# Four graph layers in one kernel: source rows found by a search on TensorE, the dense stream cut into two halves and no longer prepared in the first gather stage

## The diff under test

- The copy of x into T2 in gather 0, its extra column and the scatter of new rows in apply 0 are gone. T2 has 2 EP rows: the slots, and one row for each edge's own source.
- In gather 0 a search finds the slot of each source: `dst` is laid out as 128 blocks of 196; the source numbers are spread over the partitions by a matmul, compared with the block heads, and 12 bf16 matmuls per chunk fetch the block that each source falls in; DVE (`count`) and ACT (`side`) count in it. The indices follow at the end of the stage.
- The dense stream is cut into a first half (x to x3, stored in T3) and a second half (x3 loaded again, to out). Per stage (gather 0, apply 0, gather 1, apply 1, gather 2, relations, gather 3) the first half takes 0, 49, 49, 49, 49, 3, 0 steps and the second 0, 0, 49, 49, 49, 45, 8.
- The constant row is added in each first half (`first_bias`, on POOL in apply 0, else on DVE). ACT now scales u in all stages; the product with gamma is on POOL in apply 0 and 1 and on DVE elsewhere; clip and addition of the output are one DVE instruction everywhere.
- The setup also loads `dst` in blocks and splits block steps and source numbers in three bf16 parts (not shown).

```diff
     D0 = dram("D0", (EP, F))
-    T2 = dram("T2", (EP + NDC * CH, F + 1))
...
+    STAGES = ("a0", "c0", "a1", "c1", "a2", "r", "a3")
+    FIRST_STEPS = dict(zip(STAGES, (0, 49, 49, 49, 49, 3, 0)))
+    SECOND_STEPS = dict(zip(STAGES, (0, 0, 49, 49, 49, 45, 8)))
+    BY_POOL = {"a0": (), "c0": ("c0", "xb", "g2", "xh"), "a1": ("xb", "xh"), "c1": ("xb", "g2", "xh"),
+               "a2": ("xb", "xh"), "r": ("xb", "xh"), "a3": ()}
+    assert sum(FIRST_STEPS.values()) == NDC + 3 and sum(SECOND_STEPS.values()) == NDC + 4
+    def steps(ph, c):
+        i = STAGES.index(ph)
+        spans = []
+        for table in (FIRST_STEPS, SECOND_STEPS):
+            begin = sum(table[p] for p in STAGES[:i])
+            spans.append(range(begin + table[ph] * c // NCH, begin + table[ph] * (c + 1) // NCH))
+        return list(itertools.zip_longest(*spans))
...
+            ok, d = at(t1, 3)
+            if ok:
+                sp.wait_ge(d_x3, d + 1)
+                sp.dma_start(T3[EP + d * CH:EP + (d + 1) * CH, :].rearrange("(p g) f -> p g f", g=G),
+                             UU[d % 4][:, :, :]).then_inc(d_x3st[d % 4], 16)
+            for lag in (0, -1) if t1 == 0 else (-1,):
+                ok, d = at(t1, lag)
+                if ok:
+                    at_least(sp, d_x3, d - 3)
+                    rows = min(CH, N - d * CH)
+                    sp.dma_start(X[d % 4][0:rows // G, :, :],
+                                 x[d * CH:d * CH + rows, :].rearrange("(p g) f -> p g f", g=G)).then_inc(d_ld[d % 4], 16)
+            for lag in (0, -1) if t2 == 0 else (-1,):
+                ok, d = at(t2, lag)
+                if ok:
+                    at_least(sp, e_xh, d - 3)
+                    sp.wait_ge(d_x3st[d % 4], (d // 4 + 1) * 16)
+                    sp.dma_start(X3[d % 4][:, :, :],
+                                 T3[EP + d * CH:EP + (d + 1) * CH, :].rearrange("(p g) f -> p g f", g=G)).then_inc(e_ld[d % 4], 16)
+    def first_bias(eng, d):
+        s = d % 4
+        eng.wait_ge(d_ld[s], (d // 4) * 16 + 16)
+        at_least(eng, d_x3st[s], (d // 4) * 16)
+        eng.tensor_tensor(UU[s][:, :, :], X[s][:, :, :], wide(c0b), ALU.add).then_inc(d_x1, 1)
+    def both_biases(eng, d):
+        eng.wait_ge(d_x1, d + 1)
+        eng.tensor_tensor(X[d % 4][:, :, :], X[d % 4][:, :, :], wide(cb2), ALU.add).then_inc(d_xb, 1)
+    def times_gamma(eng, d):
+        u = UU[d % 4][:, :, :]
+        eng.wait_ge(d_v, d + 1)
+        eng.tensor_tensor(u, u, wide(g2b), ALU.mult).then_inc(d_t, 1)
+    def plus_h(eng, d):
+        eng.wait_ge(e_u3, d + 1)
+        at_least(eng, e_ost[d % 3], (d // 3) * 16)
+        eng.tensor_tensor(O[d % 3][:, :, :], X3[d % 4][:, :, :], U3[d % 2][:, :, :], ALU.add).then_inc(e_xh, 1)
...
+    def dense_dve_step(dve, ph, t1, t2):
+        ok0, d0 = at(t1, 0)
+        ok1, d1 = at(t1, 1)
+        ok2, d2 = at(t1, 2)
+        on0, n0 = at(t2, 0)
+        on1, n1 = at(t2, 1)
+        on3, n3 = at(t2, 3)
+        on2, n2 = at(t2, 2)
+        if ok2:
+            dve.wait_ge(d_r2, d2 + 1)
+            dve.scalar_tensor_tensor(SM["nm2"][:, d2 % 4, :], MV["u"][:, d2 % 4, :, 0], -1.0, SM["r2"][:, d2 % 4, :],
+                                     ALU.mult, ALU.mult).then_inc(d_nm2, 1)
+        if on1:
+            dve.wait_ge(e_r3, n1 + 1)
+            dve.scalar_tensor_tensor(SM["nm3"][:, n1 % 4, :], MV["3"][:, n1 % 4, :, 0], -1.0, SM["r3"][:, n1 % 4, :],
+                                     ALU.mult, ALU.mult).then_inc(e_nm3, 1)
+        if ok0 and "c0" not in BY_POOL[ph]:
+            first_bias(dve, d0)
         if ok1:
             dve.wait_ge(d_u, d1 + 1)
             for g in range(G):
...
+                last = dve.bn_stats(BN["u"][:, d1 % 2, g, :], UU[d1 % 4][:, g, :])
+            last.then_inc(d_bnu, 1)
         if ok0:
...
+            dve.wait_ge(d_x1, d0 + 1)
             for g in range(G):
...
+                last = dve.bn_stats(BN["x"][:, d0 % 2, g, :], UU[d0 % 4][:, g, :])
+            last.then_inc(d_bnx, 1)
+        if on3:
+            dve.wait_ge(e_r5, n3 + 1)
             for g in range(G):
...
+                last = dve.scalar_tensor_tensor(QF[:, g, :], QF[:, g, :], SM["r5"][:, n3 % 4, g:g + 1],
+                                                be3b[:, :], ALU.mult, ALU.add)
+            last.then_inc(e_o, 1)
+        if ok0:
+            dve.wait_ge(d_bnx, d0 + 1)
             for g in range(G):
...
+                last = dve.bn_aggr(MV["x"][:, d0 % 4, g, :], BN["x"][:, d0 % 2, g, :])
+            last.then_inc(d_mx, 1)
+        if ok1:
+            dve.wait_ge(d_bnu, d1 + 1)
+            for g in range(G):
+                last = dve.bn_aggr(MV["u"][:, d1 % 4, g, :], BN["u"][:, d1 % 2, g, :])
+            last.then_inc(d_mu, 1)
         if ok0:
+            dve.wait_ge(d_mx, d0 + 1)
+            dve.tensor_scalar(SM["nm1"][:, d0 % 4, :], MV["x"][:, d0 % 4, :, 0], -1.0, None, ALU.mult).then_inc(d_nm1, 1)
+        if ok1:
+            dve.wait_ge(d_mu, d1 + 1)
+            dve.scalar_tensor_tensor(SM["s2"][:, d1 % 4, :], MV["x"][:, d1 % 4, :, 1], EPS, MV["u"][:, d1 % 4, :, 1],
+                                     ALU.mult, ALU.add).then_inc(d_s2, 1)
+        if on3:
+            dve.wait_ge(e_o, n3 + 1)
+            dve.wait_ge(e_xh, n3 + 1)
+            dve.scalar_tensor_tensor(O[n3 % 3][:, :, :], QF, 0.0, O[n3 % 3][:, :, :], ALU.max, ALU.add).then_inc(e_out, 1)
+        if on0:
+            dve.wait_ge(e_ld[n0 % 4], (n0 // 4) * 16 + 16)
             for g in range(G):
...
+                last = dve.bn_stats(BN["3"][:, n0 % 2, g, :], X3[n0 % 4][:, g, :])
+            last.then_inc(e_bn, 1)
+        if ok2 and "xb" not in BY_POOL[ph]:
+            both_biases(dve, d2)
+        if on2 and "xh" not in BY_POOL[ph]:
+            plus_h(dve, n2)
+        if on0:
+            dve.wait_ge(e_bn, n0 + 1)
             for g in range(G):
...
+                last = dve.bn_aggr(MV["3"][:, n0 % 4, g, :], BN["3"][:, n0 % 2, g, :])
+            last.then_inc(e_m, 1)
+    def dense_dve_x3(dve, ph, c):
+        for t1, t2 in steps(ph, c):
+            ok2, d2 = at(t1, 2)
+            if ok2:
+                if "g2" not in BY_POOL[ph]:
+                    times_gamma(dve, d2)
+                dve.wait_ge(d_t, d2 + 1)
+                dve.wait_ge(d_xb, d2 + 1)
+                dve.tensor_tensor(UU[d2 % 4][:, :, :], UU[d2 % 4][:, :, :], X[d2 % 4][:, :, :], ALU.add).then_inc(d_x3, 1)
...
+    def dense_pool(pool, ph, c):
+        for t1, t2 in steps(ph, c):
+            ok0, d0 = at(t1, 0)
+            ok2, d2 = at(t1, 2)
+            on2, n2 = at(t2, 2)
+            if ok0 and "c0" in BY_POOL[ph]:
+                first_bias(pool, d0)
+            if ok2 and "xb" in BY_POOL[ph]:
+                both_biases(pool, d2)
+            if on2 and "xh" in BY_POOL[ph]:
+                plus_h(pool, n2)
+            if ok2 and "g2" in BY_POOL[ph]:
+                times_gamma(pool, d2)
...
+            if "scaled" in parts and ok2:
+                act.wait_ge(d_nm2, d2 + 1)
                 for g in range(G):
...
                         if first:
-                            for i in range(3):
-                                sp.dma_start(X[i][:, :, 0:F], x[i * CH:(i + 1) * CH, :].rearrange("(p g) f -> p g f", g=G)).then_inc(x_ld[i], 16)
-                        sync_wait(sp, x_st[3], c * 16)
-                        if last:
-                            row = (NDC - 1) * CH
-                            sp.dma_start(X[3][0:(N - row) // G, :, 0:F], x[row:N, :].rearrange("(p g) f -> p g f", g=G)).then_inc(x_ld[3], 16)
-                        else:
-                            sp.dma_start(X[3][:, :, 0:F], x[bass.ds((c * 4 + 3) * CH, CH), :].rearrange("(p g) f -> p g f", g=G)).then_inc(x_ld[3], 16)
-                        for i in range(4):
-                            sync_wait(sp, x_add, c * 4 + (i + 1))
-                            sp.dma_start(T2[bass.ds((c * 4 + i) * CH + EP, CH), :].rearrange("(p g) f -> p (g f)", g=G),
-                                         X[i][:, :, :].rearrange("p g f -> p (g f)")).then_inc(x_st[i], 16)
+                            source_row(0)
+                        if not last:
+                            source_row(c + 1)
                         sync_wait(sp, d_ldr[b], (q + 1) * 64)
                         sp.dma_start(D0[bass.ds(c * CH, CH), :].rearrange("(g p) f -> p g f", p=P), DR[b][:, :, :]).then_inc(st_d0[b], 16)
-                        if not last:
-                            for i in range(3):
-                                sync_wait(sp, x_st[i], c * 16 + 16)
-                                sp.dma_start(X[i][:, :, 0:F], x[bass.ds((c * 4 + 4 + i) * CH, CH), :].rearrange("(p g) f -> p g f", g=G)).then_inc(x_ld[i], 16)
-                    if ph is not None:
-                        dense_sp(sp, ph, j, k)
+                        if not first:
+                            source_store(c - 1)
...
+                def reach(c):
+                    dve.wait_ge(spread_, c + 1)
```

(178 more changed lines are left out.)

520 lines of the change are left out of this document (153 added, 367 removed).

## The computation

```python
h = relu(layernorm(x)); x = x + elu(gat0(h, src, dst) + b0)              # 4 heads, softmax per destination
h = relu(layernorm(x)); x = x + attention1(h, src, dst, edge_attr)       # no bias
h = relu(layernorm(x)); x = x + layernorm(h + relations2(h, type)) * gamma2 + beta2
h = relu(layernorm(x)); x = x + relu(layernorm(gat3(h, src, dst, self loops)) * gamma3 + beta3) + h
```

## Baseline

| | before |
|---|---|
| median of 3 runs | 4007.14 us (4001.94 to 4011.14) |
| profiled execution | 3992.89 us, span 3991.1 us |
| busy | PE 2817.7 (71%), DVE 2972.5 (74%), ACT 2244.0 (56%), POOL 2538.4 (64%) |
| DMA | 741.12 MB, mean 186 GB/s |

### Its profile

The page is one execution under the profiler, slowest core; times in us unless marked ns, Lnnn a source line. Parts: engine busy times, 40 slices in busy tenths (PEclk is TensorE's granted clock), DMA queues, the critical chain, the costliest instruction groups (busy, mean ns, idle before and its releaser), DMA issues. The chain is left out here.

```text
span 3991.1 us, 48152 instructions
## 1 busy us (share of the span) xinstructions
PE 2817.7 (71%) x8712; PEld 1361.4 (34%) x8712; DVE 2972.5 (74%) x11144; ACT 2244.0 (56%) x7436; POOL 2538.4 (64%) x2318
## 2 busy tenths in 40 slices
PE   1565561554699983666677777888888599469997
PEld 1222220221244441444444443444444333134443
DVE  3444445666599986999899998999999433479997
ACT  0222220122488873999788886777777555224443
POOL 1777770566576752666677775777777477248887
PEclk7888875555799995888777778999999799689998
DMA  2999992777455553667655444555555255379996
GB/s 70 269 275 275 271 275 101 187 192 187 113 160 158 158 149 95 210 209 212 185 153 155 150 149 131 161 160 159 163 161 162 73 166 157 98 257 335 326 333 226
DMA packets 742417, 741.12 MB, mean 186 GB/s; under 512 B 98065, under 2 KB 530610, under 8 KB 742116
## 3 DMA queue, kind: packets, MB, share of 16 engines
q1 hardware_dynamic: 698212, 650.88, 53.1%
q0 software_dynamic: 43904, 87.17, 8.8%
HBM read 486.78 MB, written 254.11 MB: 186 GB/s over the span
## 5 line engine op out<-in xcount | busy, mean ns | idle before, releaser
L699 PE MATMUL Q<-WW,U3T 128*128 128x256 f32 x1568 | 503.1, 477 | 0.0
L765 POOL DMA_INDIRECT ARENA<-T,IDX x392 | 378.5, 966 | 126.2 <-issue 106.2
L589 POOL TENSOR_TENSOR X<-X,be2b 128x512 f32<-128x512 f32 x196 | 241.1, 1230 | 291.6 <-ACT UU L659 206.5
L699 PEld LDWEIGHTS Q<-WW,U3T 128*128 128x128 f32 x1568 | 351.1, 235 | 154.4 <-issue 99.8
L879 DVE TENSOR_TENSOR X<-X,c0b 128x512 f32<-128x512 f32 x196 | 136.1, 695 | 305.2 <-DMA X<-in_x_dram 302.7
L1532 POOL DMA_INDIRECT T<-ARENA,ENDN x196 | 198.3, 1012 | 206.9 <-DVE ARENA L1474 152.9
L626 ACT ACTIVATE U<-X,SMnm,SMr 128x128 f32<-128x128 f32 x784 | 320.7, 482 | 0.0
L974 PE MATMUL BK<-ARENA,CC 128*128 128x512 f32 x392 | 241.8, 702 | 87.1 <-ACT ARENA L914 87.1
L765 POOL DMA_INDIRECT ARENA<-in_x_dram,SRC x196 | 202.4, 1033 | 148.2 <-POOLq L98 78.0
L1705 PE MATMUL BK<-ARENA,W2T 128*128 128x512 f32 x392 | 225.6, 683 | 97.6 <-DVE ARENA L1823 97.6
L893 DVE BATCH_NORM_STATS2 STS<-ARENA 128x6 f32<-128x128 f32 x784 | 169.4, 278 | 166.7 <-DMA ARENA<-T,IDX 166.7
(11 more groups left out here) (262 smaller groups left out, 7873.8 us busy)
## 6 DMA issues: line engine op xcount, KB each, us to landing
ARENA<-AL SPq DMA_DIRECT2D x296, 256.0 KB
T<-X SPq DMA_DIRECT2D x196, 258.0 KB, 3.6
ARENA<-T SPq DMA_DIRECT2D x196, 258.0 KB, 3.2
X<-T SPq DMA_DIRECT2D x196, 258.0 KB, 3.9
T<-X SPq DMA_DIRECT2D x196, 256.0 KB, 3.3
X<-in_x_dram SPq DMA_DIRECT2D x195, 256.0 KB, 6.0
out_dram<-O SPq DMA_DIRECT2D x195, 256.0 KB, 3.0
T<-ARENA SPq DMA_DIRECT2D x98, 258.0 KB
```

What stands on the lines that cost most here:

```text
L589: pool.tensor_tensor(x, x, be2b[:, :].unsqueeze(1).broadcast_to([P, G, F]), ALU.add).then_inc(d_xb, 1)
L699: last = te.matmul(Q[:, g, :], U3T[s5 % 2][:, g * P:(g + 1) * P], WW3[:, :], start=False, stop=g % 2 == 1)
L765: pool.indirect_dma_start(out=SR[b][:, g, :], out_offset=None, in_=source, in_offset=bass.IndirectOffsetOnAxis(ap=index[:, c * G + g:c * G ...
```

## Measured

The kernel now needs 7.4% more time.

The changed kernel took 4306.33 us (median of 4 runs, 4301.06 to 4312.68) against 4009.14 us for the kernel before in the same comparison: ratio 1.074, 95% interval 1.0713 to 1.0768. It is 297 us slower; forecast were 163 us more than the 4007.14 us of before, with 4260 us as the upper bound.

What follows compares the result with a forecast made beforehand. Each stage was taken to go by its own limit (POOL and DMA, DVE, ACT or PE); the stage terms, with 10 us for setup and indices, sum to plus 165 us, giving 4170 us, between 4030 and 4260 us.

Steps and rivals of the forecast that it cites:

- Gather 0 does not gain, because POOL's gather issue is as tight as the copy: Gather 0: eight gather issues fill over 10 of a chunk's 10.7 us on POOL, so removing the copy saves nothing.
- The strongest counter-case: Gather 0: POOL's issue gap falls with the copy, minus 80 us; relations: DVE sets it, minus 185; 3940 us; faster 0.17.
- Apply 0 takes 49 first halves, DVE sets 8 us a chunk: Apply 0: scatter goes, DVE gets statistics, aggregates and an addition, about 4.3 us; 8 us a chunk, plus 100 us.
- Gather 1 goes over to ACT, which scales u: Gather 1: four scalings at 0.48 us move to ACT, which sets about 10.2 us a chunk, plus 45 us.
- Apply 1 grows by the constant and the output step on a full DVE: Apply 1: the constant (0.695 us) and output step come on top of DVE at 97.4%, plus 50 us.
- gather 2 by the constant: Gather 2: the added constant row costs plus 20 us.
- Relations loses its first halves, but PE stops it: Relations: DVE loses some 4.5 of 14.3 us a chunk, but PE stops it near 12.4 us, minus 90 us.
- Gather 3 takes eight second halves: Gather 3: eight second halves are added to the stage, plus 30 us.

## Review

### Why the prediction was wrong

**Main cause.** The changed kernel is slower by 297 us mainly because its dense step runs in a closed ring over Q, the one buffer for the product of the second half, and the order of instructions on DVE closes it. The step on DVE now begins with two small instructions, nm2 and nm3 (minus mean times reciprocal standard deviation, 128 by 4 elements), that wait for the reciprocal standard deviations from ACT; ACT reaches these only behind the squares of Q, for which it waits for PE; and PE may start on Q only when DVE's last read of it, the clip and addition to the output, is done. All the DVE instructions from nm2 to that last read stand in the ring. In apply 1 one turn took 12.1 us (5.7 on DVE, 4.7 on PE, 1.7 on ACT) where a chunk took 8 us before, with DVE only 77% busy; apply 1 and gather 2 grew by 194 and 138 us. With the two small instructions alone moved behind the statistics, where the kernel before had the first of them, the kernel took 4102.91 us; with the output step alone moved up, 4198.69 us; with both 4073.27 us, against 4306.33 us as changed. No instruction was added or removed in these, so 233 of the 297 us are order: apply 1 fell by 130 us, gather 2 by 108 and gather 1 by 22, while apply 0 rose by 28. In the kernel before, nm2 moved to the head of the step cost 271 us. Of these 70 are gather 2, where DVE stood still for ACT 2.2 us a chunk; in apply 1 (136 us) and relations (64 us) DVE instructions that ran beside POOL's additions had also become longer.

**The rest is a full DVE.** With both moves the kernel is still 59 us slower than the kernel before (ratio 1.0142, 1.0125 to 1.0159). DVE is then 99% busy in apply 0 and apply 1 and 98% in gather 2; the stages stand at +140 (apply 0), +10 (gather 1), +64 (apply 1), +30 (gather 2), -104 (relations), -42 (the border behind it), +8 (gather 3) and -28 us (gather 0). These are from the profiled executions, whose spans differ by 80 us. In apply 1 the +64 us answer to the two instructions that DVE got there, the constant row at 0.68 us and the output step at 0.69 us: 1.37 us in each of 49 chunks, 67 us. In apply 0 a part is no new work but DVE instructions that ran longer beside POOL's additions. A test of the share of work, the constant row put on POOL in apply 1, saved nothing (4071.85 us; 4073.27 without it), as another DVE addition became longer; so how the 59 us divide stays open.

Point by point:

- *Gather 0 does not gain, because POOL's gather issue is as tight as the copy (0 us).* Nearly right: POOL still sets it, but 28 us came. A source gather cost 0.94 us of issue and 0.30 us ahead of it instead of 1.03 and 0.39 us, with the DMA engines 40% busy instead of 95%. The strongest counter-case, that POOL's gap would fall with the DMA traffic for minus 80 us, was true in part.
- *Apply 0 takes 49 first halves, DVE sets 8 us a chunk (+100 us).* The size came, +112 us at 8.2 us a chunk with DVE at 98%, but partly by luck. The statistics, aggregates and the addition were put at 4.3 us; as instructions of a group overlap (84 statistics at 0.27 us kept DVE busy for 17.9 us, 0.85 us for four), they come to 3.1 us. What made up the difference was not foreseen: three DVE instructions were longer while POOL added, a bias addition of the edge work 1.08 instead of 0.49 us, the addition into x3 0.90 instead of 0.68 us, and a 128 by 4 multiplication 0.90 us, against 0.14 us in the run with nm2 and nm3 moved back.
- *Gather 1 goes over to ACT, which scales u (+45 us).* Right in kind: ACT at 98%, 10.1 us a chunk for 10.2 said, +32 us; the +45 does not follow from its own 10.2 against 9.5 us, which makes 34. The order counts here too: with both moves ACT was at 100% and the stage at +10 us.
- *Apply 1 grows by the constant and the output step on a full DVE (+50 us); gather 2 by the constant (+20 us).* This is the step that failed: +194 and +138 us. Both terms were sums of busy time added to a full engine, which holds only while the engine stays full. The wait of DVE for ACT and the wait of PE for Q were put at nothing. The new order of the step was in the diff: the scaling now writes Q in place, so Q comes free only behind the output step, and nm2, with its wait, stands at the head. With the order mended, the two terms are +64 and +30 us, close to what was said; apply 1's was a little small, since 0.695 us and an output step of 0.69 us in 49 chunks are 67 us.
- *Relations loses its first halves, but PE stops it (-90 us).* The size is near, -106 us, with PE at 93% and DVE at 94% in the stretch from 3000 to 3100 us, so neither is shown to be the one that stops it. Two terms were off: a chunk took 11.8 us and not 12.4, so PE did not hold it at 12.4, and DVE fell by some 2.8 us a chunk (98.6% of 14.1 to 94% of 11.8 us), not 4.5, as the output step had come to it.
- *Gather 3 takes eight second halves (+30 us).* Too much: +6 us. The border ahead of it was left out: the kernel before ran eight lone steps at the end of relations, one after another with no edge chunk beside them, and from the last scan to the first HT evacuation 68 us passed; now 26 us.

The Trainium skill, Perfetto Trace Analysis, section Optimization Strategy, says that a gap repeating for a stretch on the engine that should be saturated can mean that there isn't SBUF or PSUM enough for the next tile. The trace agrees in part: the gap of 2.4 us a chunk on DVE stands in a ring through the single buffer Q, but the run with only the order changed closed it with the same buffer. A second Q was not tried.

### What to carry to other kernels

A stage's new time is not only busy time added to its fullest engine: for each buffer that exists once, walk the ring from its release to its next release, through every in-order queue that it crosses, and take the larger of the two. Here that is 12.1 us round the ring against some 9.5 us of DVE work. A small instruction that waits for another engine belongs as late in a step as its reader allows, and the last read of a single buffer as early as possible. If after a change no engine is full in a stage, and the waits view shows the same three or four waits once in every chunk, look for such a ring; a run that only moves instructions, and a reverse run in the kernel before, separate it from work at little cost. Read the durations of the instructions in these runs as well, since a move can bring DVE and POOL together: here it cost 28 us in apply 0, and part of what the reverse run lost.

### What the runs showed of the hardware

- DVE and POOL hold each other up. With one more addition on POOL in apply 1, a DVE addition of two SBUF tensors went from 0.68 to 1.17 us and POOL's addition from 1.27 to 1.60 us, and the stage gained 2 us instead of up to 33. The Trainium skill, SBUF — State Buffer, section SBUF: two separate sides, says that the two engines share a port pair under an exclusive lock, which a DVE instruction with two SBUF inputs takes against a POOL instruction that reads SBUF. The trace agrees: both grew.
- A small instruction can be held up until POOL's ends. In the kernel before with nm2 moved to the head, apply 1, a DVE instruction on 128 by 4 elements, 0.15 us otherwise, ended 0.02 us after the POOL addition beside it:

```profile
1859.06 1.28 POOL L609 TENSOR_TENSOR O<-O,X 128x512 f32<-128x512 f32 x1 [1.79 <-ACT O L642]
1859.10 1.26 DVE L548 SCALAR_TENSOR_TENSOR SMs<-MVx,MVu 128x4 f32<-128x4 f32 x1
```

- Order alone can make them meet. In apply 0, where moving nm2 and nm3 back took 28 us more instead of less (398 to 426 us), the lines view of 750 to 1050 us shows, with that move,

```profile
L1507 DVE SCALAR_TENSOR_TENSOR ARENA<-ARENA 128x512 f32<-128x512 f32 x34 | 59.3, 1745 | 0.0
```

  and as changed, for the same instruction,

```profile
L1507 DVE SCALAR_TENSOR_TENSOR ARENA<-ARENA 128x512 f32<-128x512 f32 x36 | 24.7, 686 | 3.2 <-issue 3.2
```

  with POOL's L492 at 1.71 instead of 1.35 us. With the move the two overlap,

```profile
844.73 1.71 POOL L492 TENSOR_TENSOR X<-X,cb 128x512 f32<-128x512 f32 x1
845.25 1.75 DVE L1507 SCALAR_TENSOR_TENSOR ARENA<-ARENA 128x512 f32<-128x512 f32 x1
```

  while as changed L1507 started at 837.80 us, when POOL's L492 had ended at 836.15 us. No run took POOL's addition away there, so that the lock is the cause is argued from the overlap.
- The granted clock of TensorE was 1.00 in gather 1, with PE 90% busy, and 0.64 in gather 2, with PE 63% busy, in the changed kernel; it was 0.50 in apply 0 with PE 38% busy. Part of the ring is the clock. The same matmuls of the product, eight a chunk, in apply 1 (1750 to 2200 us, clock 0.70, PE waiting 5.3 us a chunk for Q), then in gather 1 (1200 to 1500 us, clock 0.99):

```profile
L672 PE MATMUL Q<-WW,U3T 128*128 128x256 f32 x293 | 136.5, 646 | 0.0
```

```profile
L672 PE MATMUL Q<-WW,U3T 128*128 128x256 f32 x240 | 61.6, 401 | 0.0
```

  That is 3.7 and 2.1 us a chunk; with the two matmuls of the bias row ahead of them, 4.7 and 2.7 us, and in apply 1 of the kernel before, at 0.83, 3.6 us. By these rows the ring of 12.1 us would be near 10 us at the clock of gather 1, and 1.1 us of it would have come with the fall from 0.83 to 0.70; both are estimates, as no run held the clock. A stretch's clock is a mean of two levels, 1.00 (2.4 GHz) and 0.50 (1.2 GHz).
